# First attention of a two-layer perceiver: other steps for values, maxima, sums, queries and projection

## The diff under test

It changes the tables of steps and the order in which TensorE takes queries, projection and shift where they share a step; no operation is added or removed. `VALUES_U[j]` maps a step to the tiles whose values follow its score, `LAST_VALUES` is what is left for the next batch (behind its step `LAST_VALUES_U`), `MAX_U` are the steps with a part of the next batch's maxima, `SUMS_U`, `QUERY_U`, `OUT_U` and `SHIFT_U` the steps of the rest on TensorE, `HOLD_U` and `KEY_HIGH_U` those of copies on ScalarE. The `_STEP` tables place VectorE's other work between its eight maxima, `ROPE_K` and `KEY_LOW_K` GpSimd's between its twelve additions.

```diff
-VALUES_U = ({12: (0, 1, 2), 17: (3, 4, 5), 21: (6, 7), 25: (8, 9, 10, 11)},
-            {8: (0,), 12: (1,), 15: (2,), 16: (3, 4, 5, 6, 7), 25: (8, 9, 10, 11)})
-LAST_VALUES_U = 1
-LAST_VALUES = ((12,), (12,))
-HOLD_U = (8, 6)
-SUMS_U = (8, 4)
-MAX_U = ((3, 7, 10, 14, 17, 19, 21, 22), (3, 5, 8, 10, 13, 16, 17, 21))
-INVERT_STEP = (2, 6)
-NORM_STEP = (3, 7)
+VALUES_U = ({9: (0,), 13: (1,), 17: (2, 3, 4), 20: (5,), 24: (6, 7), 25: (8, 9, 10)},
+            {13: (0,), 15: (1, 2), 17: (3,), 19: (4,), 22: (5,), 24: (6, 7, 8), 25: (9, 10, 11)})
+LAST_VALUES_U = 5
+LAST_VALUES = ((11, 12), (12,))
+HOLD_U = (5, 5)
+SUMS_U = (5, 11)
+MAX_U = ((3, 7, 12, 15, 17, 19, 22, 23), (3, 6, 9, 12, 15, 18, 21, 24))
+INVERT_STEP = (1, 4)
+NORM_STEP = (1, 5)
 PRODUCT_STEP = (4, 8)
-QUERY_STEP = (5, 6)
-OUT_STEP = 8
-ROPE_K, KEY_LOW_K = (1, 1), (3, 6)
-KEY_HIGH_U = (12, 10)
-QUERY_U = (16, 19)
-OUT_U = 23
+QUERY_STEP = (3, 5)
+OUT_STEP = 7
+ROPE_K, KEY_LOW_K = (2, 1), (7, 6)
+KEY_HIGH_U = (15, 12)
+QUERY_U = (11, 15)
+OUT_U = 22
 SHIFT_U = 24
...
                         if u == SUMS_U[j] and behind:
                             add_keys(b - 1, 1 - j)
+                        if exists(b + 2) and j == 0 and u in QUERY_U:
+                            ...
+                            queries(i + 1, piece)
+                        if u == OUT_U and j == 0 and behind:
+                            ...
+                            project(i - 1)
                         if exists(n) and u == SHIFT_U:
...
-                        if u == OUT_U and j == 0 and behind:
-                            ...
-                            project(i - 1)
-                        if exists(b + 2) and j == 0 and u in QUERY_U:
-                            ...
-                            queries(i + 1, piece)
```

More of the change, by code:

```diff
@@ L765, in step @@
                             add_keys(b - 1, 1 - j)
+                        if exists(b + 2) and j == 0 and u in QUERY_U:
+                            piece = QUERY_U.index(u)
+                            if piece == 1:
+                                pe.wait_ge(query_low, 2 * i + 3)
+                            elif behind:
+                                pe.wait_ge(norm_done, b)
+                            queries(i + 1, piece)
+                        if u == OUT_U and j == 0 and behind:
+                            if exists(b + 2):
+                                pe.wait_ge(query_low, 2 * i + 4)
+                            project(i - 1)
                         if exists(n) and u == SHIFT_U:
@@ L773, in step @@
                             shift_rows(n)
-                        if u == OUT_U and j == 0 and behind:
-                            if exists(b + 2):
-                                pe.wait_ge(query_low, 2 * i + 4)
-                            project(i - 1)
-                        if exists(b + 2) and j == 0 and u in QUERY_U:
[L779 to L783, removed]
-                            queries(i + 1, piece)
                         if not exists(n) and u == FIRST_U:
```

## The computation

```python
q_hk  = (hidden_q @ Wq.T).reshape(b, s, H, K)
q_big = jnp.einsum('bshk,hkq->bshq', q_hk, w_kc_q)
kv_rope = kv_c * cos[None] + _rotate_half(kv_c) * sin[None]
q_r = jnp.einsum('bshq,hqr->bhsr', q_big, W_qr)
k_r = jnp.einsum('bld,hdr->bhlr', kv_rope, W_kr)
scores = jnp.einsum('bhsr,bhlr->bhsl', q_r, k_r)
attn = jax.nn.softmax(scores, axis=-1)
ctx_c = jnp.einsum('bhsl,bld->bhsd', attn, kv_rope)
ctx_lat = jnp.einsum('bhsd,hkd->bshk', ctx_c, w_kc_kv)
out = ctx_lat.reshape(b, s, H * K) @ Wo.T
```

## Where the time went without the edit

| what | value |
|---|---|
| median of 3 runs | 1711.16 us (1709.65 to 1714.15) |
| the profiled execution: own time, span | 1711.91 us, 1710.1 us |
| TensorE, VectorE, ScalarE, GpSimd busy, of the span | 1618.4, 1098.0, 695.0, 1096.2 us |
| one pass (two batches) on TensorE, first score to first score | 634.79 to 704.58 us |
| exponential of a score tile (L509), mean | 596 ns |
| values of one tile and half (L732), mean | 603 ns, 1664 of them |
| granted TensorE clock, 142 to 1288 us | 1.00 |

### Its profile

The page is one execution under the profiler, slowest core; times in us unless marked ns, Lnnn a source line. Parts: engine busy times, 40 slices in busy tenths (PEclk is TensorE's granted clock), DMA queues, the critical chain, the costliest instruction groups (busy, mean ns, idle before and its releaser), DMA issues. The chain is left out here.

```text
span 1710.1 us, 24898 instructions
## 1 busy us (share of the span) xinstructions
PE 1618.4 (95%) x7938; PEld 708.7 (41%) x7938; DVE 1098.0 (64%) x1755; ACT 695.0 (41%) x1305; POOL 1096.2 (64%) x484
## 2 busy tenths in 40 slices
PE   7799999999999999999999999999999999999998
PEld 7433332333323323233233332333656554666554
DVE  4667657675676756766667557668555677654776
ACT  1344445444454444544544445444324420424320
POOL 1189999999999999999999999992101200001300
PEclk9799999999999999999999999999999999999999
DMA  9243222232222232322223222110621100021000
GB/s 290 79 139 77 60 73 73 56 79 72 74 70 61 60 88 58 76 59 65 81 56 76 64 73 72 51 41 15 265 53 24 25 1 13 14 57 22 10 1 25
DMA packets 122346, 113.21 MB, mean 66 GB/s; under 512 B 74954, under 2 KB 104978, under 8 KB 121044
## 3 DMA queue, kind: packets, MB, share of 16 engines
q1 hardware_dynamic: 122292, 112.50, 24.1%
HBM read 44.43 MB, written 2.16 MB: 27 GB/s over the span
## 5 line engine op out<-in xcount | busy, mean ns | idle before, releaser
L446 POOL TENSOR_TENSOR shared<-shared 128x1024 f32<-128x1024 f32 x372 | 920.0, 2473 | 38.4 <-ACT shared L509 11.3
L579 DVE TENSOR_REDUCE maxes<-m_bank 128x1 f32<-128x801 f32 (+1 forms) x512 | 482.5, 984 | 345.9 <-PE m_bank L700 345.7
L509 ACT ACTIVATE shared<-s_bank 128x512 f32<-128x512 f32 (+1 forms) x832 | 470.1, 596 | 528.2 <-PE s_bank L721 515.7
L732 PE MATMUL v_bank<-shared,kv_both 128*64 128x512 f32 (+1 forms) x1664 | 395.6, 603 | 0.0
L718 PE MATMUL s_bank<-q_both,k_both 128*128 128x512 f16 (+1 forms) x832 | 323.0, 388 | 24.7 <-ACT shared L509 24.7
L721 PE MATMUL s_bank<-q_shift,k_one 65*128 65x512 f16 (+1 forms) x832 | 317.6, 382 | 1.6 <-DMA q_shift<-shift_row 1.6
L718 PEld LDWEIGHTS s_bank<-q_both,k_both 128*128 128x128 f16 (+1 forms) x832 | 81.0, 97 | 352.6 <-ACT shared L509 234.7
L1178 POOL TENSOR_TENSOR xs<-xs,xmax 128x512 f32<-128x512 f32 x32 | 33.4, 1042 | 256.6 <-DVE xmax L1397 256.6
L732 PEld LDWEIGHTS v_bank<-shared,kv_both 128*64 128x64 f32 (+1 forms) x1664 | 103.9, 136 | 205.9 <-issue 169.9
L700 PE MATMUL m_bank<-k_one,q_max 64*128 64x512 f16 (+2 forms) x512 | 132.0, 338 | 11.5 <-DVE maxes L579 10.1
L700 PE MATMUL m_bank<-k_both,q_max 64*128 64x512 f16 (+2 forms) x512 | 132.1, 338 | 0.0
(11 more groups left out here) (173 smaller groups left out, 1638.2 us busy)
## 6 DMA issues: line engine op xcount, KB each, us to landing
kv_both<-kv_next SPq DMA_DIRECT2D x32, 416.0 KB, 2.7
k_both<-k_turned SPq DMA_DIRECT2D x32, 400.2 KB, 3.3
raw<-in_ctx SPq DMA_DIRECT2D x32, 384.0 KB
q_both<-q_hi SPq DMA_DIRECT2D x128, 64.0 KB, 2.0
k_one<-k_turned SPq DMA_DIRECT2D x32, 200.1 KB, 3.0
wo<-in_wo SPq DMA_DIRECT2D x2, 2048.0 KB, 10.4
q_max<-q_hi SPq DMA_DIRECT2D x64, 64.0 KB, 1.8
q_shift<-q_lo SPq DMA_DIRECT2D x64, 64.0 KB, 2.0
```

The lines of the kernel that those rows point to most:

```text
L446: pool.tensor_tensor(sums[j][0:rows(k), :, :], before[0:rows(k), :, :], probs[k % RING][0:rows(k), :, :], ALU.add).then_inc(sum_added, 1)
L509: act.activation(probs[k % RING][0:n_rows, half, :], s_bank[u % 2][0:n_rows, :], ACT.Exp).then_inc(exp_done, 1)
L579: dve.tensor_reduce(maxes[:, g, part:part + 1], m_bank[r][:, 0:end - first], AX.X, ALU.max).then_inc(max_taken, 1)
L732: last = pe.matmul(v_bank[DC * half:DC * half + DC, :], kv[j][0:rows(t), t, :], probs[t % RING][0:rows(t), half, :], start=(t == 0), stop= ...
```

## On the chip

About level: a run takes 0.18% less time than it did.

| | before | after |
|---|---|---|
| median | 1712.40 us (1709.65 to 1717.0) | 1709.11 us (1706.12 to 1712.09) |
| profiled execution: span | 1710.1 us | 1707.1 us |
| TensorE busy | 1618.4 us | 1627.4 us |
| GpSimd busy | 1096.2 us | 1096.2 us |
| a settled pass: even interval + odd interval | 37.90 + 31.89 = 69.79 us | 37.22 + 32.19 = 69.41 us |

The ratio is 0.9982, 95% interval 0.9975 to 0.9988: 0.18% faster, 3.3 us. The prediction had 1704 us.

A forecast was written before the change was run, and what follows sets the result against it. TensorE was taken to bound the stretch: 0.8 us of waits saved less about 0.5 us for float32 places, net 0.3 to 0.6 us over sixteen pairs, 5 to 10 us. It predicted 1704 us, between 1691 and 1714.

The forecast's parts named there:

- TensorE bounds the loop: In the stretch the change acts on, TensorE is busy 69.56 of 72 us, with GpSimd close behind at 68.99.
- The waits that go: TensorE's waits from empty steps in a row and for the shift fall from 2.0 to about 1.2 us a pair.
- The groups that come: Places with float32 work on TensorE go from 16 to 19 in a pair of batches, costing about 0.5 us.
- Net 0.3 to 0.6 us a pass: Per pair of batches, the 0.8 us gain in waits less about 0.5 us for added float32 places.
- Sixteen passes, 5 to 10 us: The net gain of 0.3 to 0.6 us a pair, taken over all sixteen pairs of the loop.
- The strongest way to the other side: Step 25's group shrinks, transfers have 0.9 us less; holding each batch 0.7 us loses 22 us: 1726 us. Slower overall: 0.20.

## Review

### Why the prediction went to the right side and was twice too large

The measured outcome, 0.18% faster, is a difference of two larger sums. The new tables take 1.44 us of waits for ScalarE and VectorE out of every pass of two batches and put back about 1.0 us, most of it in more float32 groups (values or sums that stand together) on TensorE: 0.38 us are left by the passes' lengths. Only eleven of the loop's passes are settled, that is, repeat to 0.03 us, and show that gain: 4.2 us. The edges of the loop and the rest take 1.2 of that back in the profiled executions.

- *TensorE bounds the loop.* Right, but for one step. With two groups of values split in two, the stretch from the even batch's shift matmul to the odd one's grew by 0.25 us (32.19 to 32.44), one group's price, though GpSimd was busy for only 66.75 of the pass's 69.66 us. The other stretch did not grow: the added group fell into a wait of TensorE for VectorE at step 19 of the even batch.
- *The waits that go: from 2.0 to 1.2 us a pass, a gain of 0.8.* The mechanism was right, the size too small. Waits for an exponential fell from four to three, as counted, and by 0.63 us; the shift matmul's fell by 0.81: 1.44 in all. The forecast took the idle time that the trace prints (0.4 us for a wait); by the starts of the matmuls such a wait costs 0.51 to 0.58 us in all cases but one, and the shift's two waits cost 0.81 us instead of the 0.48 printed.
- *The groups that come: 0.5 us a pass, for 16 places of float32 work going to 19.* The count is right; the cost failed. Three places at the forecast's own 0.22 us are 0.66 already, and the places were counted without looking at what they stand behind. Groups on their own, 0.24 us each, went from 9 to 13, and those behind maxima, 0.14 us each, from 4 to 3: 0.82 us. Queries and projection, behind other neighbours, took 0.17 us longer, and the waits for VectorE that stayed 0.04: 1.03 us instead of 0.5.
- *Net 0.3 to 0.6 us a pass.* It came out right, 0.38, by luck: both terms were about half of what was measured, and the two errors, 0.6 and 0.5 us, cancel.
- *Sixteen passes, 5 to 10 us.* This is the step that made the time wrong. Sixteen passes at 0.38 us would have been 6.1 us. Eleven passes are settled and gained 4.2 us; the other five together lost 0.8. In the first one the change lost 1.1 us, while the granted clock stayed low for 3.1 us longer, which no run ties to the change. In the next two it lost 0.5 us, 0.34 of it in the second, where VectorE's product of keys and turns took 3.89 us in the even batch, and before it took 1.88. The last ones gained 0.8. How the first passes went in executions that were not profiled is not shown.
- *The strongest way to the other side, transfers that come too late behind the smaller group of step 25.* It did not happen: in the settled passes no matmul waits for a transfer (a weight load of the first maxima does, by 0.4 us at most, but those maxima follow their score by 0.31 us as they do elsewhere), and step 25 takes 3.28 us instead of 4.14, the price of one tile and nothing else.
- *What the prediction left out:* the two halves of the change are not equal, and they are not independent. With the odd batch's tables alone the kernel took 1703.84 us (0.9945 of before, 0.9928 to 0.9961), better than the whole change; with the even batch's alone 1711.80 us, no different from before. With VectorE's product out of the way the odd tables earn 0.56 us a pass (69.33 to 68.77, the latter read in only two early passes of the run with the odd tables alone) and the even ones cost 0.24 (68.77 to 69.01): they save a shift wait of 0.36 and a wait of 0.51 us, but leave steps 0 and 1 empty, which costs 0.58, and pay 0.34 for groups and 0.17 for queries and projection: 0.22 by this count. With the left-over tile moved back to step 1 of the even batch the kernel took 1699.22 us, 0.9916 of before.
- *A wait that both kernels have:* that product on VectorE in the even batch (L564) waits for a GpSimd addition and makes TensorE lose 0.31 us at step 19 before and 0.41 after. With the product moved behind the last maximum, before fell to 1707.24 us and after to 1703.92. The wait did not swallow the gain: without it on either side the change is still worth 0.32 us a pass.

The Trainium skill, in "SBUF — State Buffer", section "Who interferes with whom", says that a VectorE instruction with two inputs in SBUF contends with a GpSimd instruction that reads SBUF, that the lock is exclusive, and that issue order decides which of the two is blocked. The trace of this case agrees: the product has two such inputs, takes 1.89 us alone and up to 3.91 us, ending 1.75 us after the GpSimd addition that was running when it started, and GpSimd's subtraction behind it takes 3.41 us instead of 1.77.

### What to carry to other kernels

When work is only moved between the steps of a pipeline, write the whole ledger of one settled pass from the starts of the instructions, on both sides of the change, before netting it: here 1.44 us against 1.03 us, where a small error in either term is half of the result. Then count how many passes are settled, rather than all of them. And test the halves of a table change by themselves: here the odd half alone gained 0.55% where the whole gained 0.18%, and part of the difference hung on where GpSimd stood in its additions when a product on VectorE started.

### What the runs showed of the hardware

- How long VectorE's product takes goes by where GpSimd's addition (about 2.4 us) stands when it comes: in the even batch 1.89, 2.07, 2.19, 2.30, 3.64 or 3.91 us in different kernels, the same in pass after pass of one kernel. In the settled passes of all eight it ends 1.75 us after the addition that was running when it started. A change on TensorE that shifts where the two engines stand to each other gained or lost 0.3 to 0.4 us a pass here by this alone.
- A float32 group between float16 scores costs TensorE 0.24 us beside its 0.86 us a tile, and 0.14 us when it follows float16 maxima rather than a score.
- At the start of the loop the granted clock is 0.50 (1.2 GHz) for a stretch that differs between executions. From 80 to 85 us it was 0.66 in before, and 0.50 in after (the lines below, in this order); just ahead of it TensorE had waited 2.3 us for VectorE and 1.6 us for a transfer in both.

```profile
80.00:85.00 5.00, 4.75 (x17) 0.85 (x15) 1.52 (x2) 3.37 (x6) 2.35 (x2) 0.66 0.31 79
```

```profile
80.00:85.00 5.00, 5.00 (x15) 0.83 (x12) 1.56 (x2) 2.98 (x5) 1.67 (x1) 0.50 0.31 79
```

The first interval of the loop (shift matmul to shift matmul) ran from 33.25 to 37.71 us over the eight profiled executions, 33.25 where the clock was back at 1.00 by 81 us and 36.84 and 37.71 where that took until 94 and 90 us. That is more than the whole effect of the change, so spans of single executions are no measure here; settled passes are.
